# Scan layer: the decay product written to the SBUF state buffer, with the recurrence in place

## What was changed

`drive` writes its product to `hh[t % 4]` in SBUF and no longer back to the PSUM slot. `recur` reads the product there and writes the states over it. The wait for the ring buffer (`s_y`) moves ahead of `drive`, and PE waits for the product of tile t-2 (`s_u`) where it waited for the scan of tile t-2 (`s_h`) before it fills a slot.

```diff
--- before.py
+++ after.py
@@ -439,7 +439,7 @@
                 for t in range(K * B):
                     b, k = t // K, t % K
                     if t >= 2:
-                        pe.wait_ge(s_h, t - 1)
+                        pe.wait_ge(s_u, t - 1)
                     read = use(b, k)
                     turn_v(t, 1)
                     if read:
@@ -809,23 +809,21 @@
                     n, ch = k // DC, k % DC
                     v.wait_ge(s_ad, t + 1)
                     v.wait_ge(s_v, 2 * t + 2)
+                    if t >= RING:
+                        v.wait_ge(s_y, t - RING + 1)
                     if with_tiny:
-                        if t >= RING:
-                            v.wait_ge(s_y, t - RING + 1)
                         v.tensor_tensor(hh[t % RING][:, :], slot[t % 2][:, :], delta[b % 2][:, ch, :], ALU.mult)
                         v.drain()
                         v.tensor_scalar(hh[t % RING][:, :], hh[t % RING][:, :], tiny[:, ch, n:n + 1], None, ALU.mult)
                         v.scalar_tensor_tensor(slot[t % 2][:, :], Ad[t % 3][:, :], -1.0, slot[t % 2][:, :], ALU.add, ALU.mult)
                         v.drain()
-                        v.scalar_tensor_tensor(slot[t % 2][:, :], slot[t % 2][:, :], rest[:, ch, n:n + 1], hh[t % RING][:, :], ALU.mult, ALU.add).then_inc(s_u, 1)
+                        v.scalar_tensor_tensor(hh[t % RING][:, :], slot[t % 2][:, :], rest[:, ch, n:n + 1], hh[t % RING][:, :], ALU.mult, ALU.add).then_inc(s_u, 1)
                     else:
-                        v.scalar_tensor_tensor(slot[t % 2][:, :], Ad[t % 3][:, :], -1.0, slot[t % 2][:, :], ALU.add, ALU.mult).then_inc(s_u, 1)
+                        v.scalar_tensor_tensor(hh[t % RING][:, :], Ad[t % 3][:, :], -1.0, slot[t % 2][:, :], ALU.add, ALU.mult).then_inc(s_u, 1)
 
                 def recur(t):
-                    if t >= RING:
-                        v.wait_ge(s_y, t - RING + 1)
                     v.wait_ge(s_u, t + 1)
-                    v.tensor_tensor_scan(hh[t % RING][:, :], Ad[t % 3][:, :], slot[t % 2][:, :], 0.0, ALU.mult, ALU.add).then_inc(s_h, 1)
+                    v.tensor_tensor_scan(hh[t % RING][:, :], Ad[t % 3][:, :], hh[t % RING][:, :], 0.0, ALU.mult, ALU.add).then_inc(s_h, 1)
 
                 def tiles(with_tiny):
                     for t in range(K * B):
```

## The program it belongs to

```python
A_d = jnp.exp(A[None, None] * delta[..., None])
factor = jnp.where(jnp.abs(A)[None, None] < 1e-06, delta[..., None], (A_d - 1.0) / A[None, None])
B_d = factor * Bm[:, :, None, :]
def step(h, inputs):
    Ad_t, Bd_t, x_t, C_t = inputs
    h = Ad_t * h + Bd_t * x_t[..., None]
    y = jnp.einsum('bdn,bn->bd', h, C_t)
    return (h, y)
```

## Where the time went without the edit

| | before |
|---|---|
| median of 3 runs | 3951.06 us |
| the profiled execution | 3952.64 us, span 3950.3 us |
| mean granted TensorE clock | 0.901 |
| VectorE busy over the span | 2033.0 us (51%) |
| TensorE / ScalarE / GpSimd busy over the span | 3221.4 / 1559.0 / 1420.6 us |
| the scan layer's tiles, first to last scan | 65.4 to 1006.6 us |

### Profiler output for the unedited kernel

How to read it: one execution, slowest core, us unless ns; L and a number is a source line. 1 busy time by engine, 2 the same in 40 slices (tenths; PEclk the granted TensorE clock), 3 DMA queues, 4 the chain that set the end, 5 groups by cost and what they waited for, 6 DMA issues and landing times. The chain is left out here.

```text
span 3950.3 us, 54531 instructions
## 1 busy us (share of the span) xinstructions
PE 3221.4 (82%) x17260; PEld 2309.9 (58%) x17332; DVE 2033.0 (51%) x3616; ACT 1559.0 (39%) x2984; POOL 1420.6 (36%) x1200
## 2 busy tenths in 40 slices
PE   4888888888449999980599899899899659999980
PEld 2444444444348888870366556565565558888870
DVE  7999999999640000016456555555555550000005
ACT  5888888887111111111234334334334211111112
POOL 5988889987250000007123132132132150000006
PEclk7999999999659999995799899999999759999995
DMA  4432222222121112102000000000000111112105
GB/s 139 127 110 71 75 70 76 70 71 75 60 92 57 48 66 77 48 33 76 23 2 2 2 1 2 2 1 2 2 1 1 51 79 63 60 48 95 48 28 169
DMA packets 90958, 209.77 MB, mean 53 GB/s; under 512 B 12752, under 2 KB 57584, under 8 KB 86608
## 3 DMA queue, kind: packets, MB, share of 16 engines
q1 hardware_dynamic: 77168, 172.80, 12.8%
q0 software_dynamic: 12288, 33.57, 2.5%
q10 hardware_dynamic: 1248, 0.31, 0.0%
HBM read 149.37 MB, written 57.28 MB: 52 GB/s over the span
## 5 line engine op out<-in xcount | busy, mean ns | idle before, releaser
L672 POOL TENSOR_TENSOR ssm_hh<-ssm_hh,ssm_crep 128x1024 f32<-128x1024 f32 x256 | 606.3, 2371 | 114.5 <-DVE ssm_hh L828 110.7
L828 DVE TENSOR_TENSOR_SCAN ssm_hh<-ssm_Ad,ssm_slot 128x1024 f32<-128x1024 f32 x256 | 585.0, 2285 | 23.2
L410 PE MATMUL ssm_yps<-ssm_hh,ssm_diag 128*128 128x512 f32 x1024 | 508.9, 602 | 7.4 <-POOL ssm_hh L672 7.1
L1816 POOL TENSOR_TENSOR gla_th<-gla_qT,gla_hmask 128x512 f32<-128x512 f32 x128 | 139.4, 1104 | 750.8 <-DVE gla_kpad L1937 630.6
L546 ACT ACTIVATE ssm_vT<-ssm_xn,ssm_BT 128x256 f32<-128x256 f32 x960 | 407.6, 495 | 0.0
L400 PEld LDWEIGHTS ssm_slot<-g_ident,ssm_vT 128*128 128x128 f32 x2048 | 233.3, 143 | 292.2 <-DVE ssm_hh L828 131.1
L400 PE MATMUL ssm_slot<-g_ident,ssm_vT 128*128 128x128 f32 x2048 | 299.6, 281 | 90.4 <-DVE ssm_hh L828 53.6
L536 ACT ACTIVATE ssm_Ad<-ssm_delta,ssm_negA 128x1024 f32<-128x1024 f32 x256 | 293.6, 1147 | 127.5 <-DVE ssm_hh L828 115.4
L822 DVE SCALAR_TENSOR_TENSOR ssm_slot<-ssm_Ad,ssm_slot 128x1024 f32<-128x1024 f32 x256 | 309.9, 1211 | 28.9 <-PE ssm_slot L400 25.8
L1235 POOL DMA_INDIRECT f1c_got<-eout,f1c_at x64 | 81.2, 1269 | 627.2 <-DVE f1c_at L1254 600.3
L1173 ACT ACTIVATE f1e_h<-f1e_psH 128x512 f32<-128x512 f32 x160 | 95.5, 597 | 501.3 <-PE f1e_psH L1141 501.3
(11 more groups left out here) (361 smaller groups left out, 5463.4 us busy)
## 6 DMA issues: line engine op xcount, KB each, us to landing
ssm_crep<-ssm_crows SPq DMA_DIRECT2D x128, 512.0 KB, 3.7
f1w<-in_W SPq DMA_DIRECT2D x16, 1024.0 KB, 7.5
f2w<-in_W SPq DMA_DIRECT2D x16, 1024.0 KB, 7.4
slots<-zero SPq DMA_DIRECT2D x27, 384.0 KB, 4.9
f1e_rows<-slots SPq DMA_DIRECT2D x8, 1280.0 KB, 10.1
eout<-f1e_out SPq DMA_DIRECT2D x8, 1280.0 KB, 12.4
f2e_rows<-slots SPq DMA_DIRECT2D x8, 1280.0 KB, 10.0
eout<-f2e_out SPq DMA_DIRECT2D x8, 1280.0 KB, 12.3
```

The source lines that it names most:

```text
L410: last = nc.tensor.matmul(yps[:, c, h * HALF:(h + 1) * HALF], diag[:, k, :], hh[t % RING][:, h * HALF:(h + 1) * HALF], start=(n == 0), sto ...
L672: p_.tensor_tensor(hh[t % RING][:, :], hh[t % RING][:, :], crep[N % 3][:, :], ALU.mult).then_inc(s_hc, 1)
L828: v.tensor_tensor_scan(hh[t % RING][:, :], Ad[t % 3][:, :], slot[t % 2][:, :], 0.0, ALU.mult, ALU.add).then_inc(s_h, 1)
L1816: p_.tensor_tensor(Qd[q], qT[c % 3][:, q, :].unsqueeze(1).broadcast_to([P, HG, P]), hmask[:, :].unsqueeze(2).broadcast_to([P, HG, P]), ALU ...
```

## Forecast, written ahead of the run

VectorE (893 of 944 us) set the pace; afterwards scans and GpSimd's work take turns, 585 + 821 = 1406 us, +462 us. With handover overlap and semaphore latency, 3951 + 455 = 4406 us, range 4310 to 4490.

## On the chip

Slower: a run takes 10.1% more time than it did.

The changed kernel takes 4347.36 us (median of 4 runs, 4344.78 to 4348.04) against 3949.32 us for the kernel before (4 runs, 3945.7 to 3952.22). The ratio is 1.1007, 95% interval 1.0988 to 1.1026: 398 us slower. The span of the profiled execution is 4343.1 us, its mean granted TensorE clock 0.874.

The account below looks back on a forecast made before the run.

Parts of the forecast that it names:

- the sum: Scan layer's stage: scans 585 us plus all GpSimd work 821 us take turns, 1406 us against 944, +462 us.
- the handover: Between scans and GpSimd operations: overlap of about 0.1 us each takes off a little, semaphore latency adds some.
- the gain: PE refilling the PSUM slot one scan earlier gives back at most 29 + 23 = 52 us of VectorE's waits.
- What set the pace before: Scan layer before the change: VectorE, busy 893 of 944 us, sets the pace; GpSimd's multiply runs beside the scan.
- Mutual exclusion: Scan layer: scans with two SBUF inputs and GpSimd's work take turns; only products hide, +462 us.
- The strongest way to the other side: Scan at half rate leaves GpSimd enough reads, both run as before, 52 us vanish: about 3900 us; faster 0.04.
- the 23.2 us ahead of the scans: VectorE's idle time before the scans, counted within the at most 52 us that earlier slot release could give back.
- PE might bind if its clock fell: In the stage, PE, 819 us busy, does not bound the new time unless its clock falls.

## Review

### Why the prediction was right, and which term was off

The change moves the decay product from PSUM to SBUF, so that the scan reads both of its inputs from SBUF. It made the kernel 398 us slower (ratio 1.1007, interval 1.0988 to 1.1026), because from then on the scans and GpSimd's reads of SBUF took turns instead of running side by side. Forecast were 455 us, 4406 us in all, with a range that holds the measured 4347. The mechanism was the one forecast; one term of the sum, the handover, was too small, and one part of the gain had been read wrongly.

**What set the pace before.** The prediction took VectorE, busy for 893 of the stage's 944 us, as the bound, with GpSimd's multiply of 2.37 us running beside the scan of 2.29 us. Its 893 us and its 29 + 23 us of waits fill that time, so this was right. GpSimd's multiply did not bound the stage: with it replaced by two shorter fills, constants written to SBUF, the kernel before took 3943.95 us against 3949.32, and its stage, from the first scan's start to the last scan's end, took 940 us against 941.

**Mutual exclusion, the main cause.** It was forecast that a VectorE operation with two SBUF inputs and a GpSimd operation that reads SBUF exclude each other. The experiments show it. In the changed kernel the mean scan record is 3.71 us while its shortest is 2.27, and a GpSimd operation that alone takes 0.48 us has 2.44 at the median, nearly a scan's length more. With GpSimd's multiply replaced by two fills that read nothing, the changed kernel took 3954.98 us, 11 us above the same edit of the kernel before, and the scans lasted 2.29 us at the median. With the multiply cut to half of its columns, 277 us less of reading gave back 263 us (4084.22 us), and that half multiply, 1.28 us a tile, cost far more than the two fills, 1.90 us a tile. So neither GpSimd's activity nor its length counts, but its reads of SBUF. The Trainium skill, "SBUF — State Buffer", section "Who interferes with whom", states this: a DVE instruction with two SBUF inputs contends with a GpSimd instruction that reads SBUF, "not with one that only writes it"; by that rule, the traces agree in both halves: the 0.48 us operation, which reads, had 2.44 us beside the scans, and the scan beside a fill had 2.29. The strongest way to the other side, that a scan at half rate would leave GpSimd enough of the reads, is refuted as well: a scan that met a read ended 2.15 us after the read's end, only 0.14 us less than its full length.

**The gain.** PE's earlier release of the slot was said to give back at most 52 us of waits. It gave back nothing that is clear of noise: with that release alone undone the changed kernel took 4355.6 us against 4347.4, with overlapping intervals of the ratios, and its stage was no longer (1342 against 1344 us). Of those 52 us, the 23.2 us ahead of the scans had been no wait for PE at all: they fell to 7.7 us, and stayed at 7.7 with the release undone. So they go with the rest of the change, the product's new place or the earlier wait for the ring buffer; which of the two, no run separates. VectorE's waits ahead of the product even rose from 28.9 to 76.5 us, because a part of PE's input comes from GpSimd, the weighting whose record grew from 0.48 to 2.44 us. PE waited 220.0 us for it ahead of the transposes, as the group of the changed kernel's page has it:

```profile
L400 PE MATMUL ssm_slot<-g_ident,ssm_vT 128*128 128x128 f32 x2048 | 339.4, 308 | 275.9 <-POOL ssm_vT L665 220.0
```

It did no harm to the sum, since GpSimd reads while VectorE waits. Laid over each other, the records of the scans and of GpSimd's operations leave only 14 of the stage's 1344 us uncovered by either.

**The size.** The sum put the new stage at all scans plus all of GpSimd's work, 585 + 821 = 1406 us, with what handovers save and cost about cancelling. The stage took 1344 us. The mis-sized term is the handover: it was said that an overlap of about 0.1 us at each takes off a little and that semaphore latency adds some, but there are over 450 of them, and the overlap is larger. Where GpSimd waits for the semaphore of each scan, a multiply begins every 4.61 us, here in the timeline of the last batch:

```profile
1307.45 2.38 POOL L672 TENSOR_TENSOR ssm_hh<-ssm_hh,ssm_crep 128x1024 f32<-128x1024 f32 x1 [2.22 <-DVE ssm_hh L826]
1312.06 2.37 POOL L672 TENSOR_TENSOR ssm_hh<-ssm_hh,ssm_crep 128x1024 f32<-128x1024 f32 x1 [2.23 <-DVE ssm_hh L826]
```

Where it is a tile behind and its next multiply is already waiting, the pair takes less (VectorE's timeline from 605 us):

```profile
605.91 3.17 DVE L826 TENSOR_TENSOR_SCAN ssm_hh<-ssm_Ad,ssm_hh 128x1024 f32<-128x1024 f32 x1
609.00 1.19 DVE L822 SCALAR_TENSOR_TENSOR ssm_hh<-ssm_Ad,ssm_slot 128x1024 f32<-128x1024 f32 x1
610.23 3.17 DVE L826 TENSOR_TENSOR_SCAN ssm_hh<-ssm_Ad,ssm_hh 128x1024 f32<-128x1024 f32 x1
```

From scan to scan that is 4.32 us, where the two records alone are 2.29 + 2.37 = 4.66. The one that waits ends sooner after the other than its own length. Counted over the trace of the changed kernel, 253 scans had to wait for a read, and they ended 2.15 us after it, which saves 0.14 us each. 204 of GpSimd's operations had to wait for a scan, and after its end they took 0.20 us less than their own length. Together that is 35 + 41 = 76 us. The 14 us in which neither engine worked come on top: 1406 - 76 + 14 = 1344 us, the measured stage. Why the saving is 0.14 us on the one side and 0.20 on the other, no run shows. The stage grew by 403 us and the span by 393; the 10 us between lie in the rest of the program, the same code in both, which took from 2999 to 3009 us in the six profiled executions of this case.

**PE.** The prediction left open that PE might bind if its clock fell. The granted clock of the stretch did fall, from 0.99 to 0.87, so for a part of it PE ran at the lower of its two levels, 1.2 and not 2.4 GHz; PE was busy for 937 of 1348 us, where it had been for 819 of 944. It cost next to nothing: only in 14 us of the stage did neither a scan nor a GpSimd operation run, and 95% of the reading taken away came off the time.

### What to carry to other kernels

Before an operand is moved from PSUM to SBUF, count how many SBUF inputs the VectorE instruction then has, and what GpSimd does beside it. If it becomes two and GpSimd reads SBUF at the time, add their durations instead of taking the longer one: here a move that leaves each operation as long as it was made the stage 43% longer. What falls beside VectorE's other work, here the products, still overlaps: where GpSimd's reads were short enough to fit there, with the fills in place of the multiply, the move cost 8 us of the stage. A trace of the kernel before can tell in advance, by small operations with a duration far above their like, as long as the neighbour's. There, a VectorE product of 128x56 with both inputs in SBUF took 1.32 us when it began 0.01 us after a GpSimd operation of 1.26 us. Its like took 0.22 us when the two began together, and this GpSimd operation was hardly longer than its usual 1.28 us:

```profile
60.99 0.22 DVE L742 TENSOR_TENSOR g_rstd<-ssm_dm,ssm_y 128x56 f32<-128x56 f32 x1
60.99 1.33 POOL L652 TENSOR_TENSOR ssm_ww<-ssm_ww,ssm_ee 128x512 f32<-128x512 f32 x1
```

### What the runs showed that was not expected

The wait is inside the record: GpSimd's busy time rose from 821 to 1236 us with the same operations, and neither engine shows that waiting as idle time, so a busy share alone would call both engines busier when both are waiting. The shortest record of a line, beside its median, gives it away (482 against 2444 ns). And two operations that take turns cost less than their records add up to, 4.32 against 4.66 us, when the next one is already waiting.
